# Own logits two steps ahead, scales in another order, and the value product behind the scores

### What does this kernel compute?

```python
xn = layernorm(x)
# attention: 16 heads of 64, two sets of queries, keys and values, causal
a1, a2 = softmax(mask(q1 @ k1.T / 8)), softmax(mask(q2 @ k2.T / 8))
o = (a1 @ v1 - lam * (a2 @ v2)) * 0.2
attn = o.reshape(B, S, 1024) @ Wo
# experts: 64 experts of 32 slots, batch folded by tokens
logits = (xn @ phi_w.T + phi_b).reshape(t, z, 64, 32)
D = softmax(logits, axis=3)                  # over the slots of an expert
C = softmax(logits, axis=2)                  # over the experts
X = tanh(layernorm(clip(einsum('tznp,tzd->npd', D, xn))))
Y = einsum('npd,ndH->npH', X, expert_w) + expert_b
out = x + attn + einsum('tznp,npH->tzH', C, Y)
```

### What was edited?

In the own phase the logits of step n+2 are issued in step n, ahead of the shift by the maximum (before: those of n+1), and the last projection of the first group goes ahead of the first shift. On GpSimd the scales of a step come behind its attention work instead of ahead of it. The scales of the slots of the first three quarters, 12 tiles in one batch at `E_STEP`, become a batch of 8 at `E_STEP - 1` and one of 4 at `E_STEP + 2`. The value product of a group moves from `i == 3` to `i == 1`, directly behind the next group's scores.

```diff
--- before.py
+++ after.py
@@ -128,8 +128,9 @@
 FULL_AT = [N0 + (j + 1) * (NTT - OWN) - 1 for j in range(NQ)]
 SLOTS_A = NQ - 1
 SLOT_STEP = [N0 + (j + 1) * (NTT - OWN) + k for j, k in enumerate((5, 6, 5))]
-FIRST_SLOTS, LAST_SLOTS = range(QT * SLOTS_A), range(QT * SLOTS_A, NST)
+LAST_SLOTS = range(QT * SLOTS_A, NST)
 E_STEP = FULL_AT[SLOTS_A - 1] + LAG + 3
+SLOT_BATCHES = {E_STEP - 1: range(2 * QT), E_STEP + 2: range(2 * QT, QT * SLOTS_A)}
 TANH_STEPS = [(E_STEP + 2 * c + 1, E_STEP + 2 * c + 2) for c in range(SLOTS_A)]
 HIDDEN_STEP = [E_STEP + n for n in (4, 9, 11)]
 EXPERT_STEP = [E_STEP + n for n in (8, 10, 13)]
@@ -465,17 +466,18 @@
                 if n % 2 == 1:
                     normalise(n - 3)
                     normalise(n - 2)
-                for k, (at, batch) in enumerate(LN_BATCHES.items()):
-                    if n == at:
-                        scales(batch, token_var, k + 1, ROOT_STEPS * k)
-                if n == E_STEP:
-                    scales(FIRST_SLOTS, ln2, 1, 2 * ROOT_STEPS)
                 if n == 3:
                     split_values(0)
                     split_output(0)
                 if n >= OFF:
                     attend(*window(n))
-            inverse_roots(LAST_SLOTS, ln2, 2, ln2_pow)
+                for k, (at, batch) in enumerate(LN_BATCHES.items()):
+                    if n == at:
+                        scales(batch, token_var, k + 1, ROOT_STEPS * k)
+                for k, (at, batch) in enumerate(SLOT_BATCHES.items()):
+                    if n == at:
+                        scales(batch, ln2, k + 1, ROOT_STEPS * (k + 2))
+            inverse_roots(LAST_SLOTS, ln2, 3, ln2_pow)
 
         @block.tensor
         def _(pe):
@@ -675,8 +677,8 @@
                     transpose_probabilities(w_ - 1, T_ORDER[(w_ - 1) % 2])
                 if i == 1 and w_ < NV:
                     scores(w_)
-                if i == 3 and 1 <= w_ < NV:
-                    output(w_ - 1)
+                    if w_ > 0:
+                        output(w_ - 1)
                 if w_ % 2 == 0:
                     if i == 5 and u < NU:
                         for half in range(2):
@@ -726,11 +728,15 @@
                         experts(j, 1)
                 mix(some(MIX_BESIDE.get(n, 0)))
                 dispatch(n - LAG)
-                if n + 1 < STEPS:
+                if n == 0:
+                    logits(1)
+                    project(0, 3, 1)
+                    logits(2)
+                elif n <= EARLY - 2:
+                    logits(n + 2)
+                elif EARLY <= n < STEPS - 1:
                     logits(n + 1)
                 shift(n)
-                if n == 0:
-                    project(0, 3, 1)
 
             def last_slots(side, k):
                 pe.wait_ge(x_full, NQ + side)
@@ -898,9 +904,9 @@
 
             def slot_tanh(c, phase, tiles):
                 if phase == 0:
-                    act.wait_ge(root_step, 3 * ROOT_STEPS)
+                    act.wait_ge(root_step, ROOT_STEPS * (3 if c < 2 else 4))
                 else:
-                    act.wait_ge(ln2, 1 + NLN)
+                    act.wait_ge(ln2, 2 + NLN)
                 for t in range(QT * c + tiles[0], QT * c + tiles[1]):
                     nc.scalar.activation(xslot[:, t, :], xslot[:, t, :], ACT.Tanh, bias=shift[:, t:t + 1],
                                          scale=rstd[:, t:t + 1]).then_inc(th, 1)
@@ -1240,8 +1246,8 @@
                         clip_slots(j, 2)
                     if n == EXPERT_STEP[j]:
                         add_bias(j, 1)
-                if n == E_STEP:
-                    variances(FIRST_SLOTS, ln2)
+                if n in SLOT_BATCHES:
+                    variances(SLOT_BATCHES[n], ln2)
             first_tile = QT * (NQ - 1)
             dve.wait_ge(xt_mm, FULL_AT[NQ - 1] + 1)
             dve.wait_ge(x_kept, NQ)
@@ -1259,7 +1265,7 @@
                 nc.vector.bn_stats(stats[:, t, :], xslot[:, t, :])
             variances(LAST_SLOTS, ln2)
             output_low_part(NU - 1)
-            rstd_of(LAST_SLOTS, ln2, 1, ln2_pow, 1)
+            rstd_of(LAST_SLOTS, ln2, 2, ln2_pow, 1)
             for side in range(2):
                 dve.wait_ge(y_mm, NQ + side)
                 part = eb[:, first_tile + 2 * side:first_tile + 2 * side + 2, :]
```

### Where does the old version spend its time?

How to read it: one execution, slowest core, us unless ns; L and a number is a source line. 1 busy time by engine, 2 the same in 40 slices (tenths; PEclk the granted TensorE clock), 3 DMA queues, 4 the chain that set the end, 5 groups by cost and what they waited for, 6 DMA issues and landing times.

```text
span 400.2 us, 6644 instructions; the slowest of 8 cores (398.3 to 400.2 us)
## 1 busy us (share of the span) xinstructions
PE 375.0 (94%) x1928; PEld 243.0 (61%) x1928; DVE 316.6 (79%) x838; ACT 279.4 (70%) x740; POOL 291.9 (73%) x292
## 2 busy tenths in 40 slices
PE   7677799989999999999999999999999979999996
PEld 3444466656666666676767666676766646566543
DVE  0669587867897999979997999789777967768951
ACT  1668769597868875697859875888588378635621
POOL 2338957899888969898899879996979454434430
PEclk9999999999999999999999999999999989999999
DMA  7980600000100010001000100002000000410000
GB/s 131 293 207 4 255 0 2 1 2 9 38 0 1 2 46 2 1 0 49 0 2 1 48 0 2 1 2 73 0 2 2 2 1 2 154 58 0 2 0 26
DMA packets 6062, 14.20 MB, mean 35 GB/s; under 512 B 510, under 2 KB 2814, under 8 KB 5388
## 3 DMA queue, kind: packets, MB, share of 16 engines
q1 hardware_dynamic: 5740, 13.27, 11.1%
q10 hardware_dynamic: 288, 0.52, 0.6%
HBM read 13.50 MB, written 0.26 MB: 34 GB/s over the span
## 4 chain that ended last, share of the span: by engine, by line
PE 47%; DVE 18%; ACT 13%; POOL 12%; issue 7%; DMA 2%; DVEq 0%; ACTq 0%; POOLq 0%
PE ps_x L538 15%; POOL disp L403 5%; PE ps_l L163 4%; PE ps_l L165 3%; PE ps_l L164 3%; DVE dsum L1071 3%; PE ps_out L667 3%; PE ps_a L554 3%; PE ps_o L597 3%; PE ps_a L583 3%; POOL comb L415 2%; ACT e L869 2%; DMA xn<-x 2%; DVE e L1122 2%; ACT disp L835 2%
## 5 line engine op out<-in xcount | busy, mean ns | idle before, releaser
L403 POOL TENSOR_TENSOR disp<-disp,dinv 128x512 f32<-128x512 f32 x127 | 131.8, 1059 | 48.0 <-DVE dinv L1081 48.0
L538 PE MATMUL ps_x<-disp,xn 128*128 128x512 f32 x256 | 134.9, 610 | 1.7 <-POOL disp L403 1.4
L163 PE MATMUL ps_l<-phiT,xT 128*128 128x512 f32 x122 | 93.5, 766 | 0.2 <-ACT disp L835 0.2
L1071 DVE TENSOR_REDUCE dsum<-disp 128x16 f32<-128x512 f32 x128 | 86.5, 677 | 7.0 <-ACT disp L835 7.0
L835 ACT ACTIVATE disp<-disp 128x512 f32<-128x512 f32 x89 | 56.3, 633 | 15.5 <-POOL disp L354 13.1
L869 ACT ACTIVATE e<-e,neg_max 128x256 f32<-128x256 f32 (+1 forms) x128 | 56.6, 449 | 12.5 <-DVE neg_max L1122 12.4
L354 POOL TENSOR_TENSOR disp<-disp,gmax 128x512 f32<-128x512 f32 x40 | 42.0, 1049 | 21.7 <-DVE gmax L1057 21.5
L538 PEld LDWEIGHTS ps_x<-disp,xn 128*128 128x128 f32 x256 | 41.9, 190 | 14.9 <-issue 6.6
L165 PE MATMUL ps_l<-phiT,xT 128*128 128x512 f32 x122 | 48.2, 395 | 0.0
L164 PE MATMUL ps_l<-phiT,xT 128*128 128x512 f32 x122 | 48.2, 395 | 0.0
L819 ACT ACTIVATE disp<-ps_l 128x512 f32<-128x512 f32 x39 | 23.4, 601 | 31.9 <-PE ps_l L165 31.8
(11 more groups left out here) (152 smaller groups left out, 718.7 us busy)
## 6 DMA issues: line engine op xcount, KB each, us to landing
w_raw<-w SPq DMA_DIRECT2D x7, 448.0 KB, 3.3
phi_raw<-expert_w SPq DMA_DIRECT2D x2, 1024.0 KB, 5.8
phi_last<-expert_w SPq DMA_DIRECT2D x2, 1024.0 KB, 6.9
xn<-x SPq DMA_DIRECT2D x1, 1024.0 KB, 15.0
eb<-expert_b SPq DMA_DIRECT2D x4, 256.0 KB, 12.0
phi_raw<-phi_tb SPq DMA_DIRECT2D x3, 256.0 KB, 7.5
phi_last<-phi_end SPq DMA_DIRECT2D x3, 256.0 KB, 9.0
xn<-x SPq DMA_DIRECT2D x1, 768.0 KB, 11.6
```

The source lines that it names most:

```text
L163: pe.matmul(out, w_hi, m_hi, start=start, stop=False, skip_group_check=True)
L403: nc.gpsimd.tensor_tensor(part, part, dinv[:, n % R, :].unsqueeze(2).to_broadcast([P, EB, NP_]), ALU.mult).then_inc(d_norm, 1)
L538: pe.matmul(ps_x[:, 0, :], xn[:, t, :], disp[:, n % R, :], start=opens(n), stop=closes(n)).then_inc(xt_mm, 1)
L1071: nc.vector.tensor_reduce(dsum[:, n % R, :], by_expert(disp[:, n % R, :]), AX.X, ALU.add).then_inc(d_sum, 1)
```

### What were the times without the change?

| what | us |
|---|---|
| median of 3 runs | 404.66 (401.88 to 404.94) |
| the profiled execution, slowest core | 402.03 |
| span in its trace, slowest core | 400.2 (others from 398.3) |
| TensorE busy | 375.0 (94%) |
| VectorE busy | 316.6 (79%) |
| GpSimd busy | 291.9 (73%) |
| ScalarE busy | 279.4 (70%) |

### Faster or slower?

Run time went up by 1.6%.

The changed kernel took 410.22 us (409.38 to 410.82, 4 runs) against 404.31 us for the kernel before: the ratio is 1.0158, 95% interval 1.0121 to 1.0195. It is slower by 5.9 us. The forecast was 399.3 us, with a range up to 404.0.

What follows compares the result with a forecast made beforehand. The prediction took TensorE to bound the kernel through the long middle. Its terms, 2.5 + 2.7 + 0.8 = 6.0 us off 404.66, gave about 398.7; with some lost to the next limit it forecast 399.3 us, range 394.5 to 404.0.

Steps and rivals of the forecast that it cites:

- the value product put at nothing: Value product moved within a group's eight steps, behind the next group's scores: no added wait, same total, 0 us.
- The rival that the prediction named: Value product behind the scores holds back next logits 1.45 us in 15 groups, half lost: about 410 us, chance 0.11.
- First place: First group's scores, multiplied on GpSimd ahead of 12 token tiles' scales: TensorE's 2.67 us wait shrinks, 2.5 us saved.
- Second place: Scales of 12 slot tiles, eight a step earlier: waits of ScalarE (4.5 us) and TensorE (2.9 us) hidden, 2.7 us saved.
- Logits of the core's own tiles two steps ahead: Own phase: last projection ahead of the first shift, logits' copies about 0.8 us earlier, net 0.8 us saved.

### Why was the prediction wrong?

The main cause is the value product (the product of the last group's probabilities with the values, 1.46 us of TensorE) between a group's scores and the next step's logits. The kernel before with only that move took 415.55 us against 403.33, 12.2 us more. The changed kernel with only that move undone took 397.19 against 403.33. With the product left in the same step but the logits issued ahead of it, the changed kernel took 397.29 against 403.12.

**Step that failed: the value product put at nothing, as "the scores wait already for all transposed copies, so it adds no wait, and the total is the same: 0".** The product itself waits for nothing new, and its 1.46 us of work are the same at either place, but the conclusion is wrong. TensorE works through its queue in order, and the logits behind the product feed ScalarE's copy and VectorE's maxima. In group 8 of the traces the copy came 4.84 us after the start of the scores instead of 3.37, VectorE idled 1.62 us ahead of its next maximum instead of 0.17, and the maximum that step 3 needs came 6.96 us after the scores instead of 5.49. Step 3 has a product on TensorE, the shift, that subtracts this maximum from the logits. In the odd groups there was no room: in group 7 of the kernel before the maximum ended 0.06 us ahead of the shift, and in the changed kernel TensorE stood still 1.54 us for it. From 110 to 290 us the shifts waited 7.0 us in the changed kernel (7.1 with the product moved alone), and 0.6 us before.

That makes most of what can be seen: in this stretch of 180 us TensorE was busy 171.26 us in the changed kernel and 178.20 before, so it stood still 6.9 us more, and 6.4 us of them are these waits. The odd groups lose 1.5 to 1.6 us each, the even ones 0.7. In group 8, an even one, the late shift makes the exponential late (ScalarE at 215.15 us, 0.58 us long), and the logits that need its bank start at 215.87, 1.08 us behind the start of the dispatch product, where it was 0.77 us at the same place before. A second such place, at 227.03 us, has 0.72 us where 0.46 is usual. The two make 0.6 of the 0.7 us there; the other even groups were not added up. What is lost outside groups 4 to 12, some 3 of the 12 us, was not traced to a wait.

The Trainium skill, page "PSUM — Partial Sum Buffer", section "Engine vs sequencer instructions", states that the queues of ScalarE, VectorE and GpSimd are strictly first in, first out, and that matmuls start and complete in program order. The traces here agree: with 1.46 us of products put ahead of them, the logits' copy came 1.47 us later in group 8.

**Why it wasn't made good later.** From group 4 to group 12, 1.15 us of each 1.47 us became time. The maximum that the odd groups' shift reads had 0.06 us to spare, and VectorE, which makes it, was busy 56.20 us of 60 in the middle, so a delay of 1.5 us in a group of some 21.5 us could not be caught up ahead of that shift. The rival that the prediction named, half of 1.45 us lost in each of 15 groups because the product holds back the next logits, was the right mechanism. Its 410 us is close to the measured 410.22 by luck: half of 1.45 us in 15 groups is 10.9 us on top of 404.66, so its sum takes 5.5 us of gains. Measured were about 12 us lost and 6.1 gained. It had been given a chance of 0.11 only. The argument for the small chance was the absence of a new wait of the product; the question should have been who waits for what stands behind it.

**First place: 2.5 us expected, about 0.8 us found at most, not told from nothing.** The idea was that TensorE's wait of 2.67 us for the first group's scores would go, since GpSimd would multiply them ahead of the scales. It did so 4.1 us earlier. But the engine's next piece, which the dispatch product needs, starts at 44.89 instead of 44.95 us, as the same work stands ahead of it. TensorE's wait went to that product and was 1.49 us there. The claim "nobody needs those scales for three more steps" left out that their 4 us also stand ahead of what is needed. With order and batches of the scales changed the ratio was 0.9866, with the batches alone 0.9886, 0.8 us apart and inside the intervals.

**Second place: 2.7 us expected, 4.2 us found.** The mechanism was right and the term too small. With the two batches of slot scales alone, the kernel took 398.93 us against 403.12, and the distance between the scores of groups 13 and 14, where these scales fall, went from 25.6 to 21.3 us. The term counted TensorE's 2.9 us wait. Behind it TensorE ran 4 us at a mean granted clock of 0.59, which by an estimate from these rows cost 1.6 us more; with the two batches the clock stayed at 1.00.

**Logits of the core's own tiles two steps ahead: 0.8 us expected, 0.6 us measured, not told from nothing.** No row stood behind the expected figure. With them and the new scales the kernel took 397.19 us, with the scales alone 397.78, beside the same runs of before.

So the scales and these logits together save 6.1 us, where the forecast had 6.0, but by chance: one term of it was too large and another too small. The value product takes about 12 us: 12.2 moved alone, and 12.3 on top of the rest, from the two ratios to the kernel before (1.0158 with it, 0.9854 without).

### What carries over to other kernels?

When a piece of work moves on an engine with an ordered queue, its cost at the new place is not only what it waits for, but what stands behind it there: count, for the first instructions behind it that feed other engines, how far they move, how much room there is before their results are read (here 0.06 us), and how full those engines are. Issue what others wait for first, and fill in afterwards: here the same product in the same step was free behind the logits and cost 12 us ahead of them. Two pieces that change places on one engine help little if something needed soon stands behind both: here a wait of 2.67 us became one of 1.49 us at the next product.

### What did the runs show of the hardware?

GpSimd's power goes by the number of elements in a row: 2.28 us for 12, 1.66 us for 8 and 1.04 us for 4, about 0.16 us for each and 0.4 us at the start, while its other operations on the same tiles stay between 0.20 and 0.27 us. Two batches therefore cost 0.42 us more of power and six more small operations, not the whole 4 us that the prediction allowed for.

The second is the clock. At the slots a single wait of 2.9 us of TensorE was followed by 4 us at a mean granted clock of 0.59, and the wait alone is two thirds of what it cost. It isn't so after every wait: on the same core the wait of 2.67 us that ended at 45.09 us was followed by a granted clock of 1.00 up to 50 us, while two other cores of the same execution show 0.64 and 0.61 from 42 to 46 us, behind their waits at this place (2.1 and 2.4 us). What decides between the two is not shown here.
